# A router's rows turned by one transposing DMA in 13 of 16 batches

## The diff under test

For the batches 0 to 12 the slot "ht" is dropped. SyncE's queue issues one transposing DMA from `hrow` to `hT` instead, at iteration b + 5, behind the loads of queries and keys of that iteration and ahead of the copies of `join`. It waits for both halves of the rows, for the router's matmuls of the batch before and for its write to DRAM. The batches 13 to 15 stay with TensorE and ScalarE. The columns of `hT` lie in another order (token tile outermost), and all readers follow that.

```diff
-        hT = t("hT", [P, 2, DC, SEQ], FP16)
+        hT = t("hT", [P, TT, 2, DC, P], FP16)
...
+        TURNED = NB - 3
+        for b in range(TURNED):
+            del when["ht", b]
...
+                b = i - 5
+                if 0 <= b < TURNED:
+                    eng.wait_ge(s_rh, b + 1)
+                    eng.wait_ge(s_rl, b + 1)
+                    if b:
+                        eng.wait_ge(s_rt, b)
+                        eng.wait_ge(s_tw, 16 * b)
+                    eng.dma_start_transpose(hT[:, :, :, :, :].rearrange("p a l c t -> p (a l c) t"),
+                                            hrow[b % 3][:, :, :].rearrange("p a w -> p (a w)")).then_inc(s_thd, 16)
                 if 3 <= i < NB:
                     join(eng, i - 3)
...
                         if b >= 3:
                             eng.wait_ge(moe.s_sc[b % 3], 64 * (b // 3))
-                            eng.wait_ge(s_ht, b - 2)
+                            eng.wait_ge(s_thd, 16 * (b - 2))
                         eng.activation(hrow[b % 3][:, :, 0:D], hn[:, :, :], ACT.Copy).then_inc(s_rh, 1)
                     for b in now("tw", i, u):
+                        if b < TURNED:
+                            eng.wait_ge(s_thd, 16 * (b + 1))
...
                         elif kind == "rt":
                             wait_bank(eng, (kind, b))
-                            eng.wait_ge(s_th, b + 1)
+                            if b < TURNED:
+                                eng.wait_ge(s_thd, 16 * (b + 1))
+                            else:
+                                eng.wait_ge(s_th, b - TURNED + 1)
```

More of the change, by code:

```diff
@@ L127, in block_kernel @@
         moe.ps_m = [life.enter_context(nc.psum_tensor(f"ps_m{i}", [P, 2 * SEQ], FP32)) for i in range(2)]
-        moe.hT = [h.rearrange("p (b l c t) -> p b l c t", b=2, l=2, c=DC) for h in (moe.qk[1][:, 0, :], moe.q2[:, :])]
+        moe.hT_all = [h.rearrange("p (b w) -> p b w", b=2) for h in (moe.qk[1][:, 0, :], moe.q2[:, :])]
+        moe.hT = [h.rearrange("p (b a l c t) -> p b l c a t", b=2, a=TT, l=2, c=DC) for h in (moe.qk[1][:, 0, :], moe.q2[:, :])]
         moe.hf = [moe.qk[1][:, 1, 2 * BLK * i:2 * BLK * (i + 1)].bitcast(FP32) for i in range(2)]
@@ L268, in attention @@
         s_st2 = sem("s_st2"); s_pow2 = sem("s_pow2"); s_hn = sem("s_hn"); s_rh = sem("s_rh"); s_rl = sem("s_rl")
-        s_ht = sem("s_ht"); s_th = sem("s_th"); s_tw = sem("s_tw"); s_rt = sem("s_rt")
+        s_ht = sem("s_ht"); s_th = sem("s_th"); s_thd = sem("s_thd"); s_tw = sem("s_tw"); s_rt = sem("s_rt")
         s_sub = sem("s_sub")
@@ L740, in _ @@
                         if kind == "ht":
[L741 to L745, removed]
+                            eng.wait_ge(s_ht, b - TURNED + 1)
+                            eng.wait_ge(s_rt, b)
+                            eng.wait_ge(s_tw, 16 * b)
+                            eng.activation(hT[:, :, :, :, :].rearrange("p a l c t -> p (a l c t)"),
                                            bank((kind, b))[:, :].bitcast(FP16), ACT.Copy).then_inc(s_th, 1)
-                            eng.wait_ge(s_th, b + 1)
+                            eng.wait_ge(s_th, b - TURNED + 1)
                             eng.nop().then_inc(free((kind, b)), 1)
@@ L820, in _ @@
                             eng.wait_ge(moe.s_sc[b % 3], 64 * (b // 3))
-                            eng.wait_ge(s_ht, b - 2)
+                            eng.wait_ge(s_thd, 16 * (b - 2))
                         eng.activation(hrow[b % 3][:, :, 0:D], hn[:, :, :], ACT.Copy).then_inc(s_rh, 1)
                     for b in now("tw", i, u):
-                        eng.dma_start(hT_dram[b, :, :], hT[:, :, :, :].rearrange("p l c t -> p (l c t)"))\
+                        if b < TURNED:
+                            eng.wait_ge(s_thd, 16 * (b + 1))
+                        eng.dma_start(hT_dram[b, :, :], hT[:, :, :, :, :].rearrange("p a l c t -> p (a l c t)"))\
                             .then_inc(s_tw, 16)
@@ L1256, in _ @@
                             eng.wait_ge(s_rl, b + 1)
-                            if b == 0:
-                                eng.wait_ge(s_idb, 2)
+                            eng.wait_ge(s_idb, 2)
                             transpose_rows(eng, moe, bank((kind, b)), hrow[b % 3]).then_inc(s_ht, 1)
@@ L1405, in transpose_rows @@
         for tt in range(TT):
-            at = part * SEQ + tt * P
+            at = (2 * DC * tt + part) * P
             last = eng.transpose(o[:, at:at + P], hrow[:, tt, part * P:(part + 1) * P], moe.identh[:, :])
@@ L1415, in router @@
             for wl, xl in TERMS:
-                last = eng.matmul(ps[:, 16 * tt:16 * tt + NG], hT[:, xl, dc, tt * P:(tt + 1) * P],
+                last = eng.matmul(ps[:, 16 * tt:16 * tt + NG], hT[:, tt, xl, dc, :],
                                   (moe.gh, moe.gl)[wl][:, dc, :], start=dc == 0 and (wl, xl) == (0, 0),
@@ L1438, in shared_rows @@
         eng.wait_ge(moe.f_gd, NC * 2 * (blk - 1))
-    eng.dma_start(moe.hT[blk % 2][:, :, :, :, :].rearrange("p b l c t -> p b (l c t)"),
+    eng.dma_start(moe.hT_all[blk % 2],
                   hT_dram[2 * blk:2 * blk + 2, :, :].rearrange("b p c -> p b c")).then_inc(moe.f_ht[blk % 2], 16)
@@ L1458, in shared_up @@
         for wl, xl in TERMS:
-            last = eng.matmul(o[:, :], moe.sw[:, wl, at:at + P], moe.hT[blk % 2][:, :, xl, dc, :],
+            last = eng.matmul(o[:, :], moe.sw[:, wl, at:at + P], moe.hT[blk % 2][:, :, xl, dc, :, :],
                               start=dc == 0 and (wl, xl) == (0, 0), stop=dc == DC - 1 and xl == 1)
```

## The program it belongs to

```python
x = x + attention(layernorm(x), ctx, ctx, mask, ...)       # 16 heads of width 16
h = layernorm(x).reshape(4096, 256)
scores = softmax(h @ gate_w.T)                             # 8 experts
w = scores * one_hot(top_k(scores, 2)).sum(axis=1)
out = sum over e of w[:, e] * (silu(h @ gate_e.T) * (h @ up_e.T)) @ down_e.T
out = out + sigmoid(h @ shared_expert_gate_w.T) * ((silu(h @ shared_gate_w.T) * (h @ shared_up_w.T)) @ shared_down_w.T)
return x + out
```

## Where the time went without the edit

| | |
|---|---|
| median of 3 runs | 812.41 us (810.99 to 815.21) |
| the profiled execution | 812.43 us, span 810.3 us |
| TensorE busy | 738.9 us (91% of the span) |
| VectorE busy | 549.8 us (68%) |
| ScalarE busy | 397.3 us (49%) |
| GpSimd busy | 336.0 us (41%) |
| DMA, mean over the span | 146 GB/s |
| HBM read, written | 52.78 MB, 38.14 MB |

### One profiled run, no edit

One profiled execution on the slowest core, in us unless ns is written; L12 is line 12 of the kernel. 1 busy time (PEld: TensorE's weight loads), 2 busy tenths in 40 slices (PEclk: granted clock), 3 DMA queues, 4 the chain that ended last, 5 costly groups with the idle time before them and its releaser, 6 DMA issues.

```text
span 810.3 us, 21926 instructions
## 1 busy us (share of the span) xinstructions
PE 738.9 (91%) x8123; PEld 464.0 (57%) x8123; DVE 549.8 (68%) x1174; ACT 397.3 (49%) x679; POOL 336.0 (41%) x499
## 2 busy tenths in 40 slices
PE   4788899978989999998989978999999999999997
PEld 3445455545545555554454645677777777655555
DVE  6766688979888899888765688533333333358797
ACT  4225655546546666666565462344444444433331
POOL 6142235568655556445303232021121121267773
PEclk9879999989989999999999999999999999999999
DMA  5644555555544555445412213588988989834743
GB/s 176 184 153 144 171 156 170 167 167 150 163 119 143 157 160 157 150 123 168 141 48 69 87 65 108 105 167 175 168 164 174 162 166 172 156 112 124 239 145 112
DMA packets 164234, 118.26 MB, mean 146 GB/s; under 512 B 108450, under 2 KB 143522, under 8 KB 164132
## 3 DMA queue, kind: packets, MB, share of 16 engines
q1 hardware_dynamic: 146564, 82.44, 42.0%
q0 software_dynamic: 9552, 26.10, 10.6%
q10 hardware_dynamic: 8016, 8.33, 3.3%
HBM read 52.78 MB, written 38.14 MB: 112 GB/s over the span
## 4 chain that ended last, share of the span: by engine, by line
PE 52%; DVE 17%; POOL 8%; issue 7%; ACT 7%; DMA 5%; SPq 2%; ACTq 1%; DVEq 0%; POOLq 0%
PE ps_st L1887 15%; PE ps_m L1902 9%; PE ps_st L1099 6%; PE ps_o L1150 5%; POOL p L1668 5%; DVE mx L994 5%; PE ps_m L1173 4%; PE ps_st L1459 3%; PE ps_m L1249 2%; PE ps_st L1118 2%; ACT p L803 2%; DMA vx<-sorted_out,xn 2%; PE ps_st L1134 2%; PE ps_m L1160 1%; ACTq L377 1%
## 5 line engine op out<-in xcount | busy, mean ns | idle before, releaser
L994 DVE TENSOR_REDUCE mx<-ps_st 128x4 f32<-128x1024 f32 x128 | 155.7, 1217 | 31.4 <-PE ps_st L1118 23.5
L803 ACT ACTIVATE p<-ps_st 128x1024 f32<-128x1024 f32 x128 | 131.0, 1023 | 75.5 <-PE ps_st L1134 68.1
L1887 PE MATMUL ps_st<-fwh,p 128*128 x568 | 137.9, 313 | 1.7 <-DMA p<-expert_rows 1.7
L1660 POOL DMA_DIRECT2D sorted_out<-p x71 | 38.4, 541 | 181.2 <-ACT p L1717 177.6
L1887 PE MATMUL ps_st<-fwl,p 128*128 x284 | 88.8, 313 | 0.0
L1391 POOL DMA_INDIRECT expert_rows<-hrow,slot x64 | 64.1, 1002 | 48.4 <-DVE slot L1382 27.6
L1099 PE MATMUL ps_st<-maskq,identb 64*64 64x512 bf16 x512 | 53.5, 408 | 24.5 <-DVE mx L994 22.3
L1887 PEld LDWEIGHTS ps_st<-fwh,p 128*128 128x128 f16 x568 | 55.6, 98 | 28.7 <-issue 2.1
L1099 PE MATMUL ps_st<-mb_k,identb 64*64 64x512 bf16 x256 | 52.2, 404 | 16.6 <-ACT p L803 15.7
L1459 PE MATMUL ps_st<-qk,arena 128*128 128x512 f16 x264 | 61.0, 385 | 3.0 <-DVE qk L913 1.9
L1459 PE MATMUL ps_st<-q,arena 128*128 128x512 f16 x264 | 59.7, 379 | 3.3 <-DVE qk L913 2.2
(11 more groups left out here) (237 smaller groups left out, 1745.5 us busy)
## 6 DMA issues: line engine op xcount, KB each, us to landing
arena<-ffn_dram SPq DMA_DIRECT2D x20, 544.0 KB, 5.3
sorted_out<-p POOLq DMA_DIRECT2D x71, 128.0 KB, 2.9
qk_scratch<-arena SPq DMA_DIRECT2D x32, 256.0 KB, 2.6
qk<-qk_scratch SPq DMA_DIRECT2D x44, 128.0 KB, 2.9
arena<-ctx_dram SPq DMA_DIRECT2D x16, 256.0 KB, 3.8
hT_dram<-hT ACTq DMA_DIRECT2D x16, 256.0 KB, 2.6
out_dram<-xr SPq DMA_DIRECT2D x16, 256.0 KB, 3.1
xr<-x_dram SPq DMA_DIRECT2D x7, 512.0 KB, 4.4
```

Of the source, the lines that this page charges most:

```text
L803: eng.activation(expo[n % 4][:, :, :], ps_st[pair["T", n]][:, :].rearrange("p (h q) -> p h q", h=4), ACT.Exp, scale=SCALE).then_inc(s_e, 1)
L994: eng.tensor_reduce(mx[b % 2][:, qt, :].rearrange("p (h g j) -> p h g j", h=2, g=HG)[:, :, hg, :], ps_st[pair["S", 8 * b + n]][:, :].rearr ...
L1660: eng.dma_start(sorted_out[k * P:(k + 1) * P, :], ys[k % 3][:, :]).then_inc(r_st[k % 3], 16)
L1887: last = mm(o[:, 0:INTER], xgT[k % NXG][:, xl, dc, :], (fwh, fwl)[wl][:, bass.ds(e, 1), w0 + dc * INTER:w0 + (dc + 1) * INTER], start=dc = ...
```

## On the chip

Slower: a run takes 1.2% more time than it did.

The kernel after took 822.48 us (median of 10 runs, 818.13 to 827.52) against 813.49 us before (10 runs, 810.99 to 817.98): a ratio of 1.0116, with a 95% interval of 1.0086 to 1.0146, so it is slower by 7 to 12 us. The profiled execution took 818.57 us with a span of 816.4 us, the shortest but one of the change, so its trace shows 6 of these us.

What follows compares the result with a forecast made beforehand. The prediction took TensorE to bound the kernel where the change acts, with VectorE and ScalarE close behind. It summed -8 (transposes) - 1 (copy) + 3 (late or pushed-back transfers) = -6 us, giving 806 us, range 798 to 823 us.

Steps and rivals of the forecast that it cites:

- TensorE's transposes lie on the path, 13 x 0.62 = 8 us: Steady attention: transposes taken from TensorE in 13 batches, 0.62 us each, lie on the path and save 8 us.
- The copy on ScalarE brings 1 us: Attention: removing ScalarE's 1.02 us copy between two exponentials saves about 0.1 us a batch, 1 us.
- The turned rows land in about 4.1 us, with 4.6 us free, just in time: Each batch's transposing DMA: about 4.1 us to land, 4.6 us free before ScalarE's write to DRAM needs the rows.
- The rival that the forecast named: Attention's transposes land in 6 to 7 us; ScalarE and router matmuls wait; about 829 us; slower by over 0.5%: 0.27.
- Late landings and other transfers pushed back cost 3 us: SyncE's queue and ScalarE's in-order waits: late DMAs and pushed-back transfers lose 0.25 us a batch, 3 us.

## Afterwards

### Why the prediction was wrong

The forecast was 806 us, a gain of 6 us; measured was 822.48 us against 813.49, ratio 1.0116. That the time lies just inside the stated range of 798 to 823 us is luck: the range was wide, and the way to this time is none that the forecast had. The main cause is that what was removed had been free, while what was added was not. Without the turning in 12 batches, on every engine and as DMA, the kernel was no faster (817.42 us, ratio 1.0037), and four steady batches took 92.96 us against 92.94. Where the last two of the 13 DMAs stand in SyncE's queue costs about 4 us: 1.0116 falls to 1.0064 when only those two are moved behind the shared expert's loads, to 1.0071 when they go back to TensorE, and in the traces the distance between the router's matmuls of batches 11 and 12 falls from 36.56 us to 32.34 and 32.36, as it was before (32.36). Eleven transposing DMAs added to the kernel before, with nothing taken away, cost 2.5 us (ratio 1.0031, 1.0009 to 1.0054).

- "TensorE's transposes lie on the path, 13 x 0.62 = 8 us": this step failed, and with it the direction. TensorE is the busiest engine (118.9 of 130 us), but these 0.62 us stood in a wait for an exponential of ScalarE; without them the idle time there grew from 0.61 to 1.16 us. Transposes that nobody reads, put back 13 times, did not slow the kernel with all 13 DMAs and the last two behind the loads (817.14 us, ratio 1.0044, against 1.0064 without them), and the kernel that turns only batch 0 neither (1.0040 against 1.0037). The Trainium skill, page "Perfetto Trace Analysis", section "Identifying the Most-Contended Engine", warns that TensorE's busy share is not a good measure of how near it is to its limit. The trace agrees as far as it goes: with TensorE 91% busy before, 8 us of its work could go and no time was gained.
- "The copy on ScalarE brings 1 us": small, and not even that was seen. The second exponential came 0.36 us nearer to the first (1.75 us behind it instead of 2.11), and the next scores waited for VectorE's reduction at the same distance as before. VectorE was busy 112.4 us of 130 in both kernels.
- "The turned rows land in about 4.1 us, with 4.6 us free, just in time": right in its result, a little high in both sizes. They landed in 3.3 us (3.1 to 4.5), and in the batch read 3.6 us were free, since the queue's loads of queries and keys ended later there (issued at 299.79 us, needed at 303.39). The rival that the forecast named, landings of 6 to 7 us and waits for them in each batch, did not happen; between 130 and 390 us the profile has no wait of TensorE for them.
- "Late landings and other transfers pushed back cost 3 us": there were no late landings, and for eleven batches the 2.5 us measured are close in size. That pushed-back transfers are what was paid is argued and not shown. With the eleven DMAs added TensorE waited 2.2 us for queries and keys (none before) and GpSimd 24.2 us for the experts' weights (18.2 before), but in the change itself it was 0.4 and 22.0 us, and its trace is half a microsecond shorter than before from batch 0 to batch 11 (262.43 against 262.92 us).
- What no step had, and the term that is missing in its sum: the queue is one list in program order. The DMA of batch 11 waits for rows that are ready at about 385 us, and nine weight loads and the load of the shared expert's first rows, which had been issued from 377.2 us on, wait behind it. The rows were issued at 392.31 us instead of 383.15, TensorE waited 2.12 us, and the twelve matmuls behind the wait took 4.45 us instead of 2.76 at a granted clock of 0.83 in that window. The wait alone, without a DMA, is still paid by slack: with just the waits put into the kernel before, the load was issued at 389.20 us, TensorE waited 0.42 us and the ratio was 1.0012 (0.9988 to 1.0037). With the two late DMAs alone it waited 1.94 us, and batch 12 came 3.9 us later behind batch 11 than before; over all executions that kernel's ratio is 1.0020 (0.9985 to 1.0054).

The Trainium skill, page "VectorE: DVE Perf Modes", section "The three transpose paths", gives 390 ns for one 128x128 transpose in bf16 on TensorE and 1309 ns for one by DMA. Here, in fp16, eight on TensorE took 0.62 us by the timeline, with a copy of 1.02 us on ScalarE behind them, and eight as one DMA 3.3 us to landing. The Trainium skill, page "VectorE: DVE Perf Modes", section "Rules for kernel authors", takes TensorE where a result in PSUM will do, and the DMA otherwise. The rows here are wanted in SBUF, which would speak for the DMA; the measured time (ratio 1.0116) does not, and it decides.

What stays open is the rest of the loss, some 5 of the 9 us. The eleven early DMAs alone cost 0.31%, the change with the same eleven and without the last two 0.71% (1.0044 to 1.0098). The intervals overlap, so the 0.4% between them may be chance. The new order of the columns has no part in it (0.9989, 0.9958 to 1.0021). The kernels that turn only batch 0 stand at 1.0037 and 1.0040, above what they should cost; their routing is another one, and no run here parts that from the rest. The clock may carry a part: the mean granted clock over the executions was 0.973 for the change, 0.976 with batch 0 alone turned, 0.978 with the eleven DMAs added, and 0.980 to 0.982 for the kernel before beside the other runs. Work for TensorE that nobody reads did not bring it back, and no run parts cause and effect here. One trace can't place a loss of this size either: with the last two back on TensorE the profiled execution was 6.8 us late at 112.8 us already, 19 us ahead of its first transposing DMA, at a granted clock of 0.88 in the first 124 us against 0.94 before.

### What to carry to other kernels

Before counting an engine's saved busy time as saved time, look at the idle time right beside it: work that fits into a wait which stays comes back as a longer wait. A DMA put into a shared queue can cost twice, by itself and, where its data come late, by everything that stands behind it; look for it in the iterations where the queue does something else than usual, here the last two of 13. A distance between two instructions on either side of the suspected place, in the traces of several kernels, tells a loss of 4 us that the total times, up to 1% apart from run to run, barely do. Put such an issue behind the loads that are ready, or let the old path do those iterations.

### What the runs showed of the hardware

- One transposing DMA of 128x1024 in fp16 (256 KB) held SyncE's queue for 1.26 us at the issue, about three times one of the 0.42 us issues ahead of it, and landed in 3.3 us; the plain write of the same 256 KB by ScalarE's queue landed in 2.4 us. It made 1,056 packets (13,728 for 13).
- The same wait of TensorE for the shared expert's rows, 2.12 and 1.94 us, was followed by the half clock in one run (4.45 us for twelve matmuls) and by the full one in another (2.76 us). In the second the clock fell 24 us later, behind a wait of 2.39 us (granted clock 0.66 from 421 to 426 us); in the first it stayed full behind a wait of 2.39 us in that place. The run times of one program go on the whole with the mean granted clock: the fastest of the change took 818.13 us at 0.981, the slowest 827.52 us at 0.970.
